# A routed four-expert attention layer: blocks of 256 rows in place of blocks of 512

**Profiler page.** One profiled execution on the slowest core, in us unless ns is written; L12 is line 12 of the kernel. 1 busy time (PEld: TensorE's weight loads), 2 busy tenths in 40 slices (PEclk: granted clock), 3 DMA queues, 4 the chain that ended last, 5 costly groups with the idle time before them and its releaser, 6 DMA issues. The chain is left out here.

```text
span 3471.3 us, 100880 instructions
## 1 busy us (share of the span) xinstructions
PE 3182.8 (92%) x40545; PEld 2511.2 (72%) x40545; DVE 1991.7 (57%) x3880; ACT 1492.2 (43%) x3031; POOL 1345.5 (39%) x1140
## 2 busy tenths in 40 slices
PE   8609999999999999599999759999999999999996
PEld 6507777777777777378778647788777888778885
DVE  5105444455454554266665516777777777777674
ACT  3204544544454454222222125555555555555542
POOL 1002222222222222355564434554545545455453
PEclk9859999999999999699999879999999999999997
DMA  4491112121111211212311244454444444444431
GB/s 157 180 385 58 59 55 60 54 65 56 56 59 54 65 56 43 82 55 76 111 67 64 83 148 132 157 169 140 149 145 141 159 149 151 159 151 155 157 109 46
DMA packets 262642, 383.31 MB, mean 110 GB/s; under 512 B 85219, under 2 KB 150884, under 8 KB 251878
## 3 DMA queue, kind: packets, MB, share of 16 engines
q1 hardware_dynamic: 222182, 276.36, 24.6%
q0 software_dynamic: 17280, 51.41, 4.1%
q10 hardware_dynamic: 22912, 51.72, 3.9%
HBM read 263.31 MB, written 122.36 MB: 111 GB/s over the span
## 5 line engine op out<-in xcount | busy, mean ns | idle before, releaser
L2240 PE MATMUL e_bank_k<-e_xt,e_w 128*128 128x512 f32 x1824 | 496.9, 411 | 2.4 <-ACT e_kt L2511 2.4
L2160 POOL TENSOR_TENSOR e_w<-e_raw,e_w 128x1024 fp32r<-128x1024 f32 x152 | 366.9, 2437 | 156.2 <-ACT e_w L2480 155.8
L628 PE MATMUL c_bank_k<-c_cth,c_wk 128*128 128x512 f32 x1536 | 415.0, 412 | 0.8 <-DVE c_vend L921 0.8
L628 PE MATMUL c_bank_k<-c_wv,c_cth 128*128 128x512 f32 x1536 | 414.3, 411 | 0.0
L789 ACT ACTIVATE c_probs<-c_bank_s,c_negmax 128x257 f32<-128x257 f32 x512 | 236.8, 473 | 332.6 <-DVE c_negmax L875 240.3
L2240 PEld LDWEIGHTS e_bank_k<-e_xt,e_w 128*128 128x128 f32 x1824 | 324.1, 190 | 75.8 <-issue 9.6
L869 DVE COPY c_v<-c_bank_k 128x512 f32<-128x512 f32 x256 | 177.0, 691 | 292.3 <-PE c_bank_k L628 290.3
L628 PEld LDWEIGHTS c_bank_k<-c_cth,c_wk 128*128 128x128 f32 x1536 | 271.4, 190 | 81.5 <-issue 26.2
L628 PEld LDWEIGHTS c_bank_k<-c_wv,c_cth 128*128 128x128 f32 x1536 | 269.8, 189 | 80.8 <-issue 26.0
L2538 ACT ACTIVATE e_ex<-e_ex 128x512 f32<-128x512 f32 x304 | 190.0, 630 | 248.0 <-DVE e_ex L2715 247.1
L2179 POOL TENSOR_TENSOR e_y<-e_y,e_x 128x512 f32<-128x512 f32 x76 | 97.7, 1285 | 449.4 <-DVE e_x L2754 255.3
(11 more groups left out here) (255 smaller groups left out, 6044.8 us busy)
## 6 DMA issues: line engine op xcount, KB each, us to landing
e_raw<-w SPq DMA_DIRECT2D x76, 1024.0 KB, 6.1
e_vw<-values_scratch SPq DMA_DIRECT2D x152, 256.0 KB, 4.1
rows_scratch<-c_pad ACTq DMA_DIRECT2D x4, 9520.0 KB, 32.1
c_ct<-ctx_t SPq DMA_DIRECT2D x128, 256.0 KB, 3.2
e_xr<-rows_scratch SPq DMA_DIRECT2D x19, 1024.0 KB, 6.0
values_scratch<-e_vs SPq DMA_DIRECT2D x76, 256.0 KB, 2.0
n_x<-x SPq DMA_DIRECT2D x8, 1024.0 KB, 5.3
q_scratch<-n_qt ACTq DMA_DIRECT2D x8, 1024.0 KB, 4.5
```

Of the source, the lines that this page charges most:

```text
L628: last = nc.tensor.matmul(bank_k[k][:], lhs, rhs, start=(c == 0 and q == 0), stop=(c == CC - 1 and q == 2))
L2160: nc.gpsimd.tensor_tensor(w[m][1][:, c], raw[RAW[m]][:, c], w[m][0][:, c].bitcast(F32), ALU.subtract).then_inc(s_w_split, 1)
L2240: last = nc.tensor.matmul(bank_k[bank][:], lhs, rhs, start=(c == 0 and q == 0), stop=(c == C - 1 and q == 2))
```

**Starting point.**

| what | value |
|---|---|
| time of the profiled execution, its span | 3473.06 us, 3471.3 us |
| PE, DVE, ACT, POOL busy, whole span | 92%, 57%, 43%, 39% |
| 2650 to 3050 us: PE, DVE, ACT, POOL busy, of 400 us | 392.65, 293.89, 210.35, 207.45 us |
| the same stretch: granted PE clock, DMA share | 1.00, 0.46 |
| first and last PE instruction of the expert stage | 2022.89, 3458.08 us |
| the same PE step in two blocks that follow each other, on the chain of waits | 2712.63 and 2785.34 us |
| `e_ex` exponential (L2538), `e_pt` copy (L2547), ACT, mean | 630, 601 ns |
| `e_kt` of 512 and of 32 columns (L2509, L2511), ACT, mean | 685, 293 ns |
| sums of one tile on PE (L2356 x64), scores of one tile (L2331) | 1.99, 0.98 us |
| `e_x` bias (L2754), DVE, and `e_w` low part (L2160), POOL, mean | 2043, 2437 ns |

**Task.**

```python
probs = softmax(x @ router_w + router_b); _, top2 = top_k(probs, 2)
for e in range(4):
    member = (top2 == e).any(-1)
    ...                                   # xg: the tokens of e, in order
    q, k, v = xg @ wq[e] + bq[e], xg @ wk[e] + bk[e], xg @ wv[e] + bv[e]
    att = einsum('bqhd,bkhd->bhqk', q, k) * 0.5
    att = softmax(where(validg[:, None, None, :], att, -1e9))
    y = einsum('bhqk,bkhd->bqhd', att, v).reshape(b, s, d) @ wo[e] + bo[e]
    out = out.at[bidx, order].add(wg[..., None] * y)
```

**Change tried.** The list is cut into 35 blocks of 256 rows (8960 rows in place of 9728). A block has two query tiles. Its key and query products have 256 moving columns, and two of them share a bank; value and output products keep 512. Weights are still loaded and split once for each block, so 35 times; all four have a raw buffer of their own, and are loaded up to three blocks ahead. The order of the work within a block is new on every engine. Before the first block DVE writes the low parts in place of POOL.

```diff
-SUPS = TOK * 2 // N + EXPERTS - 1
+NB = 2 * P
+TB = NB // P
+BLOCKS = TOK * 2 // NB + EXPERTS - 1
...
-        raw = [sb(f"e_raw{k}", [P, C, D]) for k in range(2)]
+        raw = [sb(f"e_raw{m}", [P, C, D]) for m in range(4)]
...
@@ tensor: products
+                    for c in range(C):
+                        for q, (a, d) in enumerate(PASSES):
+                            last = nc.tensor.matmul(bank_k[bank][:, part * NB:(part + 1) * NB],
+                                                    w[m][a][:, c, g * P:(g + 1) * P], xt[d][:, c, :],
...
@@ tensor: one block
+                half("k", 0, 0)
+                turn(s, 0, 0)
+                half("k", 0, 1)
+                turn(s, 0, 1)
+                half("k", 1, 0)
+                turn(s, 0, 2)
+                half("k", 1, 1)
+                turn(s, 0, 3)
+                half("q", 0, 0)
+                scores(s, 1)
+                half("q", 0, 1)
+                sums(s, 0)
+                half("v", 0, 0)
+                turn_sums(s, 0)
+                half("v", 0, 1)
+                if going:
+                    turn_codes(n)
+                half("o", 0, 0)
+                half("o", 0, 1)
+                turn(s, 1, 0)
+                half("q", 1, 0)
+                turn(s, 1, 1)
+                half("q", 1, 1)
+                turn(s, 1, 2)
+                half("v", 1, 0)
+                turn(s, 1, 3)
+                half("v", 1, 1)
+                if going:
+                    scores(n, 0)
+                if s + 2 <= LAST:
+                    turn_rows(s + 2, 0)
+                sums(s, 1)
+                if s + 2 <= LAST:
+                    turn_rows(s + 2, 1)
+                half("o", 1, 0)
+                turn_sums(s, 1)
+                half("o", 1, 1)
...
@@ scalar: one block, its first and last steps
+                if s > 0:
+                    result(s - 1, 0)
+                turned(s, 0, 0)
+                if s > 0:
+                    output_hi(s - 1, 1)
+                turned(s, 0, 1)
...
+                turned(s, 1, 2)
+                if more:
+                    w_hi(s + 2, QQ, 0)
+                if going:
+                    values(n, 1)
+                if more:
+                    rows_hi(s + 2, 0)
+                if going:
+                    exp(n * TB, 0)
+                    exp(n * TB, 1)
+                if more:
+                    rows_hi(s + 2, 1)
+                if going:
+                    exp(n * TB, 2)
+                    exp(n * TB, 3)
+                if more:
+                    w_hi(s + 2, QQ, 1)
+                    w_hi(s + 2, VQ, 0)
+                    w_hi(s + 2, VQ, 1)
...
@@ vector: one block
+                if s > 0:
+                    for j in range(TB):
+                        add_bias(s - 1, j)
+                turned(s, 0, HG - 1)
...
+                turned(s, 1, HG - 1)
+                if going:
+                    shift(n * TB, 0)
+                if more:
+                    rows_lo(s + 2, 0)
+                if going:
+                    shift(n * TB, 1)
+                normalise(s, 1)
+                if more:
+                    rows_lo(s + 2, 1)
+                if going:
+                    shift(n * TB, 2)
+                output(s, 1)
+                if going:
+                    shift(n * TB, 3)
                     for r in range(HG):
-                        if more:
-                            shift(m + 1, r)
...
+                        total_of(n * TB, r)
```

More of the change, by code:

```diff
@@ L1834, in _ @@
[L1834 to L1838, removed]
+            step(nc.vector.tensor_reduce(owner[:, 1:BLOCKS + 1], reached[:], X, ALU.add))
@@ L1881, in moe_phase @@
[L1881 to L1899, removed]
+    QQ, KQ, VQ, OQ = range(4)
@@ new lines, in moe_phase, with place_chunk, place @@
+    LAST = BLOCKS - 1
+    KW = HALO + 2 * NB + HALO
+    ORDER = (("k", 0), ("k", 1), ("q", 0), ("v", 0), ("o", 0), ("q", 1), ("v", 1), ("o", 1))
+    chunk_at = {}
+    t_at = {}
+    o_at = {}
+    split_at = {}
+    def place_chunk(s, what):
+        chunk_at[s, what] = (len(chunk_at) % 2, len(chunk_at) // 2)
+    def place(table, key):
+        table[key] = len(table)
+    for kind in "kqv":
+        for i in range(2):
+            place_chunk(-1, (kind, i))
+    for n in range(2):
+        for i in range(2):
+            place(t_at, ("rows", n, i))
@@ new lines, in moe_phase @@
+    place(o_at, ("codes", 0))
+    for m in (KQ, QQ, VQ):
+        place(split_at, (1, m))
+    for s in range(BLOCKS):
+        for what in ORDER:
+            if (what[0] == "o" or s < LAST) and (s, what) != (0, ("o", 0)):
+                place_chunk(s, what)
+        for j in range(TB):
+            for r in range(HG):
+                place(t_at, ("turn", s, j, r))
+            place(o_at, ("sums", s, j))
+            place(o_at, ("turned", s, j))
+            if j == 0 and s < LAST:
+                place(o_at, ("codes", s + 1))
+        if s + 2 <= LAST:
+            for i in range(2):
+                place(t_at, ("rows", s + 2, i))
+            place(split_at, (s + 2, KQ))
+        place(split_at, (s, OQ))
+        if s + 2 <= LAST:
+            place(split_at, (s + 2, QQ))
+            place(split_at, (s + 2, VQ))
@@ L1911, in moe_phase @@
+        xr = sb("e_xr", [P, TB, D])
+        xt = [sb(f"e_xt{k}", [P, C, NB], F32R) for k in range(2)]
+        qt = sb("e_qt", [P, C, 2, NB])
         kt = sb("e_kt", [P, C, KW])
@@ L1986, in moe_phase, with wait_done, wait_free @@
         block = ctx.enter_context(nc.Block())
[L1988 to L2004, removed]
+        def wait_done(eng, at):
+            bank, u = at
+            eng.wait_ge(s_k[bank], u + 1)
+        def wait_free(eng, at):
+            bank, u = at
+            eng.wait_ge(s_k_free[bank], u + 1)
         @block.sync
@@ L2136, in _ @@
-            bodies(sp, body)
+            e += [expert(1), expert(2)]
+            at += [first_row(1), first_row(2)]
+            load_rows(at[1], 1)
+            load_w(e[1], 1, KQ)
+            load_bias_qk(e[1], 1)
+            load_codes(at[1], 1)
+            load_w(e[1], 1, QQ)
+            store_v(0, 0)
+            store_v(0, 1)
+            load_w(e[1], 1, VQ)
+            load_v(0, 0)
+            load_w(e[0], 0, OQ)
+            load_rows(at[2], 2)
+            load_w(e[2], 2, KQ)
+            load_w(e[2], 2, QQ)
@@ new lines, in _ @@
+            for s in range(BLOCKS):
+                n = s + 1
+                load_bo(e[s], s)
+                if n <= LAST:
+                    load_set(e[n], at[n], n)
+                if s + 2 <= LAST:
+                    load_w(e[s + 2], s + 2, VQ)
+                    load_bias_qk(e[s + 2], s + 2)
+                if s + 3 <= LAST:
+                    e.append(expert(s + 3))
+                    at.append(first_row(s + 3))
+                if n <= LAST:
+                    store_v(n, 0)
+                if s + 3 <= LAST:
+                    load_w(e[s + 3], s + 3, KQ)
+                if s + 2 <= LAST:
+                    load_codes(at[s + 2], s + 2)
+                load_v(s, 1)
+                if n <= LAST:
+                    load_w(e[n], n, OQ)
+                    store_v(n, 1)
+                if s + 3 <= LAST:
+                    load_w(e[s + 3], s + 3, QQ)
+                if n <= LAST:
+                    load_v(n, 0)
+                if s + 3 <= LAST:
+                    load_rows(at[s + 3], s + 3)
@@ L2228, in _, with weights @@
             output_lo(MTILES - 1)
-            rows_out(LAST, SUP - 1, 0, (0, 6 + 8 * LAST + 2))
+            rows_out(LAST, 0)
+            rows_out(LAST, 1)
         @block.tensor
         def _(pe):
-            def product(bank, u, part, pairs):
-                if part == 0:
-                    need(pe, s_k_free[bank], u)
-                for c in (0, 1) if part == 0 else (2, 3):
-                    for q, (a, d) in enumerate(PASSES):
-                        lhs, rhs = pairs(c, a, d)
-                        last = nc.tensor.matmul(bank_k[bank][:], lhs, rhs, start=(c == 0 and q == 0),
-                                                stop=(c == C - 1 and q == 2))
+            def weights(n, m, k):
+                if n == 0 and m != OQ:
+                    pe.wait_ge(s_w0_split, 2 * (KQ, QQ, VQ).index(m) + k + 1)
+                else:
+                    pe.wait_ge(s_w_split, 2 * split_at[n, m] + k + 1)
@@ L2305, in scores, with turn_codes @@
-            def scores(s, j, b, last=False):
-                m = s * SUP + j
-                if j == 0:
-                    for g in (2, 3):
-                        bank, u = use(s - 1, ("q", g))
-                        need(pe, s_k_free[bank], u + 1)
-                    need(pe, s_codes, 6 * s + 6)
-                if j == SUP - 1 and not last:
-                    for g in (1, 3):
-                        bank, u = use(s, ("k", g))
-                        need(pe, s_k_free[bank], u + 1)
-                need(pe, s_shift, HG * m)
```

(223 more changed lines are left out.)

867 lines of the change are left out of this document (298 added, 569 removed).

**Predicted.** The prediction took PE to bound the expert stage, with waits for ACT's order: 2050 us to the first scores + 34 periods x 41 + 57 to the end = 3501, so 3505 us as time, range 3420 to 3575.

**After the run.** Change in run time: +3.5%.

The kernel with blocks of 256 rows takes 3597.34 us (median of 4 runs, 3590.6 to 3608.69), the kernel before 3476.88 us: a ratio of 1.035, 95% interval 1.0323 to 1.0377. It is 120 us slower. The profiled execution took 3598.14 us, its span is 3596.4 us.

What follows compares the result with a forecast made beforehand.

Steps and rivals of the forecast that it cites:

- the named mechanism: ACT, block turn: last exponential, three weight copies and a result precede the copy emptying the turned bank; PE waits 4.5 us.
- PE stand still for 4.5 us in every block: Turned bank: ACT's copy empties it 15.6 us after the scores began, while PE wants it at 11.1.
- 0.13 us for a product of 256 columns: Key and query products on PE: estimated without a measured row, 96 x 0.13 us in a block.
- the first scores come 27 us earlier: Start of the stage: half as many first products and DVE writing low parts save some 27 us, giving about 2050 us.
- 57 us from the last block's first scores to the end: End of the stage: 57 us for two tiles, against 91 us for four before.
- The 1 us in the second tile: Second tile of each block: PE waits about 1 us more, where a weight copy again precedes a turned copy on ACT.
- the period comes to 41 us: One block of 256 rows: PE's work of 35.8 us plus waits of 4.5 and about 1 us, over 34 periods.
- 35.8 us of PE's own work: PE in one block: 96 x 0.13, 48 x 0.233, and two tiles at about 5.4 and 1.2 us.
- The other side: ACT's weight copies fall into unseen waits, PE stays filled, period 38 us, time 3405 us; faster had chance 0.33.
- The other rival: DVE bias step grows under more POOL work: period 43 us, time 3570 us; no chance of its own given.

**Why the prediction was wrong.**

The prediction was 3505 us, between 3420 and 3575, and slower rather than faster. The kernel took 3597 us, 3.5% over the one before. The direction and the named mechanism held; the period of a block was mis-sized.

**The main cause, shown.** Three weight copies of 1.06 us stand on ACT between the last exponential of a block and the copy that empties the bank of turned probabilities. PE stands still for 3.46 us in every block, and in 29 of 33 blocks runs at half clock for some time behind it. With nothing but these three copies moved between the exponentials, where ACT waits for DVE, the kernel took 3432 us: 165 us less, and 1.2% below the kernel with blocks of 512. With one of the three moved it took 3520 us.

**What was right.** The prediction had PE stand still for 4.5 us in every block for ACT's order: it was 3.46 us, since the last exponential ended 10.5 us after the scores began and not 11, and the five operations behind it, each overlapping the next a little, took 4 us and not 4.6. It estimated 0.13 us for a product of 256 columns: twelve took 1.42 us on the chain, 0.12 each, at the full clock. It had the first scores come 27 us earlier: 28.6. It took 57 us from the last block's first scores to the end: 52. The 1 us in the second tile was a wait of 0.62 for ACT; another of 0.72 us, for the output copy on DVE ahead of the turned codes, was not listed.

**The step that failed: "the period comes to 41 us".** It was 44.2, and the 34 of them (the first is shorter) took 1494 us where 1394 were forecast. The failure is in two terms that it put at nothing: the slow clock behind the wait, 1.59 us a block, and PE's stops for its instructions with what goes with them, 1.23 us. A period runs from the scores of a block's first tile to those of the next block's; the scores of the second tile divide it into a first half, with the ACT wait, and a second. By the runs the period divides so:

| part of a block | us | from |
|---|---|---|
| without the ACT wait, slow clock and transfers | 38.55 | three copies moved and small weight loads (3412 us): halves of 17.41 and 21.14 |
| ACT wait beyond the 0.62 that stays | 2.84 | 3.46 - 0.62 |
| slow clock behind that wait | 1.59 | first half 21.84, and 20.25 with PE kept busy in the gap |
| second half above 21.14 | 1.23 | 22.37 - 21.14; stops of PE with the transfers, late turned copies, slow clock behind both |
| sum | 44.21 | |

The first two lines are 41.4, and the prediction's sum is 41.3. That they agree so well is in part luck: its wait for ACT was 1.0 us too large and that in the second tile 0.4, while its 35.8 us of PE's own work was 0.8 too small (38.55 less 1.96 of waits) and the wait of 0.72 us was missing. It took every duration at the full clock, though the last blocks of the kernel before showed what a PE with waits of some 0.8 to 1.4 us between its steps gets: a granted clock of 0.72 from 3400 to 3471 us. With full weight loads PE also stopped for up to 3.4 us in the middle of a run of products; with loads of 64 KB these stops were all but gone (1.6 us in all, 22.7 in the changed kernel), the second half fell to 21.30 us, and the kernel took 3570 us.

The Trainium skill, "TensorE: Matmul & The Clock Gate", section "HAM oscillation — how this bites in real kernels", describes a kernel that idles once per tile and so runs part of each tile at the lower clock. This trace agrees, with a clock of 0.50 in the five microseconds behind the wait; with the 1.59 us that the runs showed afterwards, the forecast would have been about 3505 + 34 x 1.59 = 3559 us.

**The other side** was that ACT's copies would fall into waits, and the time be 3405 us. In the kernel as it was changed they did not. The waits existed, though: with the copies moved into them the kernel took 3432 us, and 3412 us with the small weight loads as well. So the price of that case was right to 27 us, and the order of three instructions stood between the two. The other rival, a DVE bias step that grows under more POOL work, did not come about: it took 1630 ns on average, and 2043 before. It grew only where POOL's low parts were put in one row behind the gathers, to 9.99 us for one step.

**Why a block of 256 does not win more even then.** A block costs 38.55 to 39.3 us for 256 rows, against 36.35. The products cost the same: 0.12 us for 256 columns, 0.233 for 512. Waits in the block, 1.96 us in place of 0.6, take part of the difference; PE is also busy for 36.5 us in place of 35.7. What makes up for it is the two ends of the stage (28.6 and 39.3 us shorter in the changed kernel) and the list being 8% shorter.

**What PE stops for.** The stops without a wait of the program are waits for PE's own instructions. Each of the eleven in the changed kernel ends 1.2 to 1.6 us after a DMA packet of 16384 bytes of the kind "instruction", and there is one such packet for each 256 instructions of PE. The Trainium skill, "Runtime: NRT & Kernel Launch", section "Instruction fetch mechanics", says that an engine's instructions come by DMA in blocks, at a cost mostly hidden. The trace agrees on the blocks; the cost was hidden in the kernel before (no stop ahead of its last block), and was not here, with stops of up to 3.39 us.

**What stays open.** By which way the weights' transfers make these packets start late was not isolated; that they do is shown by the small loads. Nor was it isolated how much of the 1.23 us each of its parts is: the stops themselves are 0.69 us a block, the waits for late turned copies 0.11, and the rest was not divided further.

**What to carry to other kernels.**

When work that is done once per block is kept and the block is halved, look at each engine's list for where it stands: a ready instruction written ahead of an awaited one costs about its length in every block (a copy of 1.06 us moved away took 0.95 us off the wait), even if the engine is busy only 55% of the time. Put it where that engine waits for another. And price a wait of PE of 3 us with what follows it: here 2.84 us of wait brought 1.59 us of slow clock, filling the wait gave back the slow clock, and shortening it gave back both, until the next wait came into view.

**What the runs showed of the hardware.**

- The granted clock fell behind a PE wait of 3.46 us in 29 of 33 blocks and behind one of 2.51 us in 13 of 33. With 24 products of no use in the gap it did not fall there in any; later in the block, behind a wait of 1.06 us ahead of the sums, it fell in some.
- A product of 256 columns in fp32r takes half the time of one of 512 (0.12 and 0.233 us), with its 128x128 weight load beside it; four transposes of 128 columns take 0.44 us, 0.11 each, hardly less.
- Two bias steps on DVE, 3.13 us in the changed kernel, took 10.65 us while POOL ran five subtractions back to back (9.32 and 1.28 us): one step of 9.99 us lay across them, and the other took 0.74.
- A gather that the program holds until the scattered store of the block before has landed waited 6.25 us for it.
- PE stopped for up to 3.39 us in the middle of a run of small products until 1.2 to 1.6 us after a 16384-byte packet of its instructions: 22.7 us in all at a DMA share of 0.55, 1.6 us at 0.28, and none ahead of the last block in the kernel before, at 0.46.
